# Powers of the attention sum first and alone on GpSimd, transfers behind all powers

## What was changed

On GpSimd the joint power of rows X, T0 and T1 is cut in two. T1's power and product come first, right behind those of X1, with semaphores of their own. The power of X and T0 and the product of T0 follow. Only then come the waits for the transfers, the transfer that adds the expert sum to x1, and the quarters. The wait for the halves now stands ahead of that transfer too. On ScalarE the normalisation of z2 moves ahead of the weighted expert tile and waits for T1's own semaphore.

```diff
--- before.py
+++ after.py
@@ -231,6 +231,7 @@
         weighted_ready = sem("weighted_ready")
 
         rstd_t_ready, shift_t_ready = sem("rstd_t_ready"), sem("shift_t_ready")
+        rstd_t1_ready, shift_t1_ready = sem("rstd_t1_ready"), sem("shift_t1_ready")
         rstd_x1_ready, shift_x1_ready = sem("rstd_x1_ready"), sem("shift_x1_ready")
         carried_ready = sem("carried_ready")
         halves_added, quarters_added, experts_added = (
@@ -627,6 +628,12 @@
                     wait_for(act, z3_turned, g - 1)
                     normalise(z3, x1[:, (q - 3) % UNROLL], X1, z3_ready)
 
+                g = s - 1
+                if live(g):
+                    wait_for(act, shift_t1_ready, g)
+                    wait_for(act, z2_turned, g - 1)
+                    normalise(z2, t1[:, (q - 1) % UNROLL], T1, z2_ready)
+
                 g = s - 4
                 if live(g):
                     wait_for(act, gates_ready, g)
@@ -637,12 +644,6 @@
                         last = act.activation(weighted[:, q, e, t * C:(t + 1) * C], expert_pairs[t % PAIRS][:, e * C:(e + 1) * C], ACT.Copy,
                                               scale=gates[:, t, e:e + 1])
                     last.then_inc(weighted_scalar_ready, 1)
-
-                g = s - 1
-                if live(g):
-                    act.wait_ge(shift_t_ready, count(s))
-                    wait_for(act, z2_turned, g - 1)
-                    normalise(z2, t1[:, (q - 1) % UNROLL], T1, z2_ready)
 
             act.wait_ge(mix_loaded, 16 * MIX_LOADS)
             run_steps(act, step)
@@ -918,26 +919,31 @@
                     pool.tensor_tensor(rstd[:, X1], var_eps[:, X1], minus_half[:, 0], ALU.pow).then_inc(rstd_x1_ready, 1)
                     wait_for(pool, rstd_x1_ready, s - 3)
                     pool.tensor_tensor(shift[:, X1], neg_mean[:, X1], rstd[:, X1], ALU.mult).then_inc(shift_x1_ready, 1)
+                if live(s - 1):
+                    pool.wait_ge(var_eps_ready, count(s + 1))
+                    wait_for(pool, z2_ready, s - 2)
+                    pool.tensor_tensor(rstd[:, T1], var_eps[:, T1], minus_half[:, 0], ALU.pow).then_inc(rstd_t1_ready, 1)
+                    wait_for(pool, rstd_t1_ready, s - 1)
+                    pool.tensor_tensor(shift[:, T1], neg_mean[:, T1], rstd[:, T1], ALU.mult).then_inc(shift_t1_ready, 1)
+                if live(s):
+                    lo, hi = (X if live(s + 1) else T0), T0 + 1
+                    pool.wait_ge(var_eps_ready, count(s + 1))
+                    wait_for(pool, z1_ready, s - 1)
+                    wait_for(pool, t0_ready, s)
+                    pool.tensor_tensor(rstd[:, lo:hi], var_eps[:, lo:hi], minus_half[:, 0:hi - lo], ALU.pow).then_inc(rstd_t_ready, 1)
+                    pool.wait_ge(rstd_t_ready, count(s + 1))
+                    pool.tensor_tensor(shift[:, T0], neg_mean[:, T0], rstd[:, T0], ALU.mult).then_inc(shift_t_ready, 1)
+
                 if live(s - 6) and not direct(s - 6):
                     wait_for(pool, experts_added, s - 6, 16)
                     wait_for(pool, y_sum_ready, s - 7, 16)
+                if not direct(s - 5):
+                    wait_for(pool, halves_added, s - 5, 16)
+                if live(s - 5) or live(s - 6):
                     pool.tensor_tensor(paced[:, 2, q:q + 1], minus_half[:, 0, 0:1], minus_half[:, 0, 0:1], ALU.add)
+                if live(s - 6) and not direct(s - 6):
                     slot = (q - 6) % UNROLL
                     add_tokens(weighted[:, slot, 0], x1[:, slot].rearrange("p t c -> p (t c)"), y_sum_ready)
-
-                if statistics_rows(s):
-                    pool.wait_ge(var_eps_ready, count(s + 1))
-                if not direct(s - 5):
-                    wait_for(pool, halves_added, s - 5, 16)
-                if live(s) or live(s - 1):
-                    lo, hi = (X if live(s + 1) else T0 if live(s) else T1), (T1 if live(s - 1) else T0) + 1
-                    wait_for(pool, z1_ready, s - 1)
-                    wait_for(pool, z2_ready, s - 2)
-                    wait_for(pool, t0_ready, s)
-                    pool.tensor_tensor(rstd[:, lo:hi], var_eps[:, lo:hi], minus_half[:, 0:hi - lo], ALU.pow).then_inc(rstd_t_ready, 1)
-                    rows = slice(max(lo, T0), hi)
-                    pool.wait_ge(rstd_t_ready, count(s + 1))
-                    pool.tensor_tensor(shift[:, rows], neg_mean[:, rows], rstd[:, rows], ALU.mult).then_inc(shift_t_ready, 1)
                 if live(s - 5) and not direct(s - 5):
                     add_halves((q - 5) % UNROLL, 2, quarters_added)
```

## The computation

```python
def _block(x, ...):
    t = _ln(t, ln0_g, ln0_b)
    y1 = _ln(t, ln1_g, ln1_b)
    t = t + jnp.einsum('btc,oc->bto', jax.nn.sigmoid(y1) * y1, W_out)
    y2 = _ln(t, ln2_g, ln2_b)
    wht = jnp.einsum('btc,oc->bto', y2, W_whiten)
    k = jnp.square(jax.nn.relu(jnp.einsum('btc,hc->bth', wht, W_key)))
    kv = jnp.einsum('bth,ch->btc', k, W_value)
    r = jax.nn.sigmoid(jnp.einsum('btc,oc->bto', wht, W_recep))
    t = t + r * kv
...
x = x + _block(_ln_c(x)) + _block(transposed _ln_c(x))
t = _to_tokens(x)
router_probs = jax.nn.softmax(_ln_t(t) @ router_w + router_b)
top_p, top_i = jax.lax.top_k(router_probs, 2)
t = t + sum over the two of top_p * (_ln_t(t) @ expert_w[top_i] + expert_b[top_i])
```

## Where the time went without the edit

| what | us |
|---|---|
| median of three runs | 2172.95 (2172.36 to 2173.01) |
| the profiled execution | 2173.21 |
| its span in the trace | 2171.4 |
| TensorE busy | 2112.3 (97%) |
| VectorE busy | 1947.6 (90%) |
| ScalarE busy | 1791.3 (82%) |
| GpSimd busy | 1122.1 (52%) |
| DMA queue of GpSimd, share of 16 engines | 73.9% |
| granted TensorE clock, mean | 0.995 of full speed |

### Profiler output for the unedited kernel

The page is one execution under the profiler, slowest core; times in us unless marked ns, Lnnn a source line. Parts: engine busy times, 40 slices in busy tenths (PEclk is TensorE's granted clock), DMA queues, the critical chain, the costliest instruction groups (busy, mean ns, idle before and its releaser), DMA issues.

```text
span 2171.4 us, 49211 instructions
## 1 busy us (share of the span) xinstructions
PE 2112.3 (97%) x13404; PEld 1843.4 (85%) x13404; DVE 1947.6 (90%) x6548; ACT 1791.3 (82%) x4356; POOL 1122.1 (52%) x1550
## 2 busy tenths in 40 slices
PE   4999999999999999999999999999999999999998
PEld 2888888888888888888888888888888888888887
DVE  5898999999999999999999999999999999999975
ACT  3888888888888888888888888888888888888874
POOL 1355555555555555555555555555555555555543
PEclk8999999999999999999999999999999999999999
DMA  2488998998998998998899899899899899889977
GB/s 66 88 161 169 179 177 173 177 180 172 177 178 174 176 180 172 177 180 171 174 181 177 171 177 178 174 178 177 172 177 180 173 176 179 173 172 180 174 147 141
DMA packets 241032, 366.88 MB, mean 169 GB/s; under 512 B 27363, under 2 KB 159715, under 8 KB 224868
## 3 DMA queue, kind: packets, MB, share of 16 engines
q0 software_dynamic: 91008, 297.84, 73.9%
q1 hardware_dynamic: 149988, 68.63, 12.6%
HBM read 35.01 MB, written 33.55 MB: 32 GB/s over the span
## 4 chain that ended last, share of the span: by engine, by line
PE 55%; POOL 14%; issue 13%; DMA 10%; DVE 4%; ACT 3%; POOLq 1%; SPq 0%; DVEq 0%; ACTq 0%
PE psum L435 14%; DMA weighted<-weighted 10%; PE psum L376 9%; PE psum L377 9%; PE psum L378 9%; POOL rstd L937 7%; PE psum L410 6%; PE psum L498 3%; PE psum L506 3%; ACT z L558 2%; PE psum L463 2%; DVE bn L700 2%; PE psum L462 2%; POOL rstd L918 2%; POOL weighted L891 1%
## 5 line engine op out<-in xcount | busy, mean ns | idle before, releaser
L558 ACT ACTIVATE z<-t,shift,rstd 128x128 f32<-128x128 f32 x1024 | 420.6, 484 | 172.3 <-POOL shift L940 172.3
L435 PE MATMUL psum<-wvalue,squared 128*128 128x128 f32 x4096 | 532.5, 278 | 1.1 <-issue 0.6
L435 PEld LDWEIGHTS psum<-wvalue,squared 128*128 128x128 f32 x4096 | 486.9, 192 | 45.9 <-DVE weighted L841 40.4
L841 DVE TENSOR_TENSOR weighted<-psum,gates 128x1024 f32<-128x1024 f32 x384 | 465.4, 1212 | 52.3 <-PE psum L378 40.1
L376 PE MATMUL psum<-exp_hi,z_hi 128*128 128x512 f32 x1024 | 417.2, 407 | 1.0 <-DVE weighted L841 1.0
L377 PE MATMUL psum<-exp_lo,z_hi 128*128 128x512 f32 x1024 | 406.5, 397 | 0.0
L378 PE MATMUL psum<-exp_hi,z_lo 128*128 128x512 f32 x1024 | 404.9, 395 | 0.0
L887 POOL DMA_DIRECT2D weighted<-weighted x378 | 398.6, 1060 | 4.1 <-issue 4.0
L937 POOL TENSOR_TENSOR rstd<-var_eps,minus_half 128x12 f32<-128x12 f32 (+1 forms) x129 | 330.5, 2562 | 36.2 <-DVE var_eps L710 36.2
L599 ACT ACTIVATE relu<-psum 128x512 f32<-128x512 f32 x512 | 305.1, 596 | 16.2 <-PE psum L378 2.6
L604 ACT ACTIVATE squared<-relu 128x512 f32<-128x512 f32 x512 | 308.7, 632 | 0.0
(11 more groups left out here) (99 smaller groups left out, 4214.4 us busy)
## 6 DMA issues: line engine op xcount, KB each, us to landing
weighted<-weighted POOLq DMA_DIRECT2D x126, 1024.0 KB, 9.0
weighted<-weighted POOLq DMA_DIRECT2D x126, 512.0 KB, 4.7
x_in<-in_x SPq DMA_DIRECT2D x512, 64.0 KB, 2.2
t<-x_tok POOLq DMA_DIRECT2D x128, 256.0 KB, 6.0
out<-y_out SPq DMA_DIRECT2D x512, 64.0 KB, 1.6
weighted<-weighted POOLq DMA_DIRECT2D x126, 256.0 KB, 6.8
weighted<-x POOLq DMA_DIRECT2D x126, 256.0 KB, 4.0
raw_exp<-in_expert_w SPq DMA_DIRECT2D x1, 512.0 KB
```

Of the source, the lines that this page charges most:

```text
L435: last = pe.matmul(value[:, t * C:(t + 1) * C], squared[:, j, t * P:(t + 1) * P], wvalue[:, j, :], start=(j == 0), stop=(j == HB - 1))
L558: last = act.activation(dst[:, t, :], src[:, t, :], ACT.Identity, bias=shift[:, row, t:t + 1], scale=rstd[:, row, t:t + 1])
L841: dve.tensor_tensor(weighted[:, q, :, t * C:(t + 1) * C], expert_pairs[t % PAIRS].rearrange("p (e c) -> p e c", e=E), gates[:, t, :].unsqu ...
```

## On the chip

Run time went down by 1.7%.

The changed kernel takes 2135.12 us (median of 4 runs, 2134.38 to 2136.62); the kernel before took 2172.65 us beside it (4 runs). The ratio is 0.983 with a 95% interval of 0.9818 to 0.9843: 1.7% faster, 37.5 us. The profiled execution's span fell from 2171.4 to 2134.8 us.

What follows compares the result with a forecast made beforehand. The prediction took TensorE, busy 97% of the span, to bound the kernel. Removing its waits for normalised tiles was worth 24 us, taken as 22 because some turns of z1 stay, giving 2151 us, range 2142 to 2163.

Steps and rivals of the forecast that it cites:

- The direction and the place of the gain: TensorE's 20.8 us of waits for ScalarE's normalised tiles shrink, VectorE's 0.35 us a step stays; faster by over 0.2%: 0.84.
- The size: All TensorE waits for normalised tiles going gives 24 us over 128 steps; a few turns of z1 stay, so 22 us.
- TensorE bounds the kernel: TensorE is busy for 97% of the span, and a step of one group takes it about 16.4 us.
- Other steps lose less or nothing, since the transfers drift against the step.: TensorE's turn of z2 was 1.23 us late in the one step examined; other steps were held to lose less or nothing.
- The split and ScalarE's order as what makes z2 early.: T1's four-column power (1.04 us) follows the variances; ScalarE does z2 right after z3, some 4.7 us before the old time.
- The slower end: ScalarE's late weighted tile pushes z3_hi, z2_hi and z1 back 0.3 us a step; about 2188 us; slower by over 0.2%: 0.07.

## Looking back

### Why the prediction was wrong

It forecast 2151 us with a range of 2142 to 2163; the kernel takes 2135.1.

The main cause of the gain: before, a loop through GpSimd and its transfers set the step (the work on one group of 512 tokens). GpSimd issues the transfers that add the eight expert results in halves, quarters and eighths, and then the transfer of y, which adds the sum to x1. Quarters landed, eighths were issued and landed, y was issued, then GpSimd computed the joint power and product (2.83 us), and only then issued the next quarters: 16.39 us, with 0.09 us of room between the landing of the eighths and the end of GpSimd's wait for them. The change computes the powers while the eighths are in flight, so they leave the loop, the room grows to 1.33 us, and TensorE's pace of 16.13 us sets the step. Two experiments show it. A useless power and a small follower in that loop put the quarters off by 1.37 us and made the kernel before 165.8 us slower (2335.5 us, one execution); the same instructions at the same place of the changed kernel put them off by 1.57 us and cost 1.7 us (2136.6 us). And moving the joint power alone, neither split nor with ScalarE reordered, took the kernel from 2169.7 to 2139.1 us and to the same step of 16.13 us.

- *The direction and the place of the gain* were right: TensorE's wait for z2, a normalised tile, ahead of its turn (the product with the identity) vanished, and its 0.35 us a step for VectorE's weighted tile of expert results stayed. But the wait came from a path that the prediction did not have. Of its three reasons (the powers ahead of the waits for transfers, the split, ScalarE's order) only the first was needed for the shorter step, and that it takes work out of a loop was not foreseen.
- *The size: "20.8 / 109 = 0.19 us a step, over 128 steps 24 us", cut to 22.* This is the step that failed: it took the listed waits of TensorE for normalised tiles (20.8 us in the middle of the trace) for all that could be won there. The list holds only what stands out behind modelled ends. Counted by the starts of the weight loads, the stretch up to the turn of z2 took 0.328 us more a step before (1.221 against 0.893), and the turn after a wait took 0.048 us less; over 125 steps that is 41.0 minus 6.0, or 35 us in place of the 22. TensorE's busy time fell by 19.6 us with the same instructions, so about half of the gain had been booked as busy. The Trainium skill says in its page Perfetto Trace Analysis, in the note that opens it, that for judging how close a kernel is to its roofline matmul busy time is a bad metric, since matmuls are pipelined; the trace agrees, with those 19.6 us.
- *"TensorE bounds the kernel"*, read from 97% busy, is the premise under that size. It did not; it waited for z2 over 0.1 us in 119 of 125 steps, since the loop took 16.39 us a step and TensorE's own pace is 16.13. The page before had it in its chain: PE 55%, with POOL, issue and DMA at 37% together.
- *"Other steps lose less or nothing, since the transfers drift against the step."* The loop of the transfers was itself the step, so there was nothing for them to drift against: the wait before z2's turn came back in 119 of 125 steps, though of changing length.
- *The split and ScalarE's order as what makes z2 early.* In the changed kernel z2's shift is there 1.37 us behind the variances, close to the forecast 1.3, but they were not needed: without them z2 was in time too. The split alone, in the old place, made the kernel 3.1% slower (2236.3 us), because it lengthens the loop by 0.60 us, and the step grew by 0.58; most of TensorE's wait then moved to the products of the router.
- *The slower end, ScalarE's weighted tile, now late, pushing z1 back,* did not come: in the step shown the tile ends at 1017.1 us, and ScalarE then stands idle for 1.04 us until TensorE has turned z3.

It stays open why taking the power out of the loop by issuing the quarters ahead of it won nothing (2181.6 us, 0.6% slower). From issue to landing the quarters then took 7.05 us instead of 4.70 and filled the loop again; that the transfer of y (3.5 us of it still to land when they start, against 0.4) and the loads and stores in flight at that point are the reason was not isolated.

### What to carry to other kernels

When a wait is small but there in nearly every step, look for a loop that closes once a step: follow the chain of waits around, and ask at each hand-over whether the waiting side had room. Here the work of an engine that was half idle cost nearly its full length where it lay in that loop, and next to nothing where the loop had room; an extra instruction of known length, put in and timed, tells which. A busy share near 100% of a pipelined engine is no proof that it sets the pace: compare starts.

### What the hardware showed that was not expected

A power of GpSimd shows a longer span right behind an issue of a transfer. The kernel before, then the one with the joint power moved alone, then the one with the quarters issued ahead of the power:

```profile
1015.36 0.93 POOL L891 DMA_DIRECT2D weighted<-x  x1 [0.95 <-issue]
1016.01 2.61 POOL L937 TENSOR_TENSOR rstd<-var_eps,minus_half 128x12 f32<-128x12 f32 x1
...
1012.70 2.27 POOL L928 TENSOR_TENSOR rstd<-var_eps,minus_half 128x12 f32<-128x12 f32 x1 [1.44 <-DVE var_eps L710]
...
1001.33 1.20 POOL L887 DMA_DIRECT2D weighted<-weighted  x1
1001.89 2.96 POOL L941 TENSOR_TENSOR rstd<-var_eps,minus_half 128x12 f32<-128x12 f32 x1
```

The power is hardly dearer there. Its span begins before that of the issue ends (1015.36 + 0.93 = 1016.29), by 0.27 us on average in the kernel before and 0.63 with the quarters ahead, and it is longer by 0.33 and 0.68 us: the overlap and some 0.05 us. On four columns it is the same: 1.34 us with 0.27 of overlap, 1.01 to 1.05 without. Spans on that engine are rough, but these repeat across the kernels here.

The landing of one and the same 512 KB transfer went from 4.6 to 7.0 us (medians of the kernels' pages) with its place in the step. Issued 2.2 to 4.9 us behind the transfer of y it took 4.6 to 4.7 us; 0.65 us behind it 5.9, 6.1 and 7.0 us. So a later issue can land nearly as early: the 1.57 us by which the useless power put it off came back as 1.29 us of faster landing.
